# Stacking the query parts by nine SBUF-to-SBUF transfers in place of a round trip through DRAM

## The chip, the cores and the metric

The kernel runs on one core of a Trainium2 chip. The metric is the device time of one execution in microseconds (us). Matrix products run on TensorE (PE), elementwise work on VectorE (DVE), ScalarE (ACT) and GpSimd (POOL). SyncE (SP) issues the DMAs, which 16 DMA engines carry out.

## The reference

A decoder block on `x` of 4 batches x 512 positions x 128 channels, and a context of 4 x 154 x 96:

```
x = layernorm(x + ssm(x))              # state space model: 16 states per channel, a scan over the 512 positions
x = layernorm(x + cross_attention(x, ctx))     # 16 heads of 8 channels, 154 keys
x = layernorm(x + moe(x))              # 8 experts, the best 2 of each position
```

In the cross attention `q = (x @ q_w + q_b)` and `k = ctx @ k_w + k_b` are split into 16 heads of 8, `softmax(q k^T / sqrt(8))` weighs the values, and `@ proj_w + proj_b` follows.

## The kernel before

Channels lie on the partitions and the 512 positions of a batch along the free dimension. The work is a software pipeline over the four batches. In one step the scan of batch p (stage 1), the cross attention of batch b = p - 1 (stage 2) and the experts of batch c = p - 2 (stage 3) run side by side. A planner (`plan`, lines 73 to 176) gives each task a due time within a step of 66 units and sorts; each engine then walks its own list in that order (`run_steps`, line 336), and semaphores join the lists. Nothing is reordered at run time: an engine that waits for one task holds up all behind it. For SP this order is the order of the DMA issues too.

The part that the change touches is how the queries come to TensorE. To keep the products of q and k exact enough in bf16, q (`qf`, 128 channels x 512 positions) is split into three bf16 parts: ACT casts part 0 (`first`, line 524), POOL subtracts it (`rest`, line 455), ACT casts part 1 (`second`, line 528), POOL subtracts again for part 2 (`third`, line 459). The parts are `qp[0]` to `qp[2]`, each 128 rows of 1 KB; row d * 16 + h holds channel d of head h.

The score product wants another layout: `qs` has, for each head, 72 rows: the 8 channels of part 0 three times, then those of part 1 three times, then part 2's. Against them stand the three parts of k in `ks`, so that one product over 72 rows sums all nine pairs of parts. In `qs` a row is a partition of 16 heads x 512 positions, 16 KB. Rows 96 to 98 hold the parts of the negated maximum (`m0`, `m1`, line 403, transfers from `nmp`, 8 rows of 1 KB to one row).

Before the change SP does this in two steps: `q_store` (line 394) writes part j to the DRAM tensor `q_parts`, when that part is ready, and `q_stack` (line 399) reads it back into the 24 rows of `qs` of this part, with a source that repeats three times. All three stacks are issued behind the three stores. `k_stack` (line 387) does the same for k and is issued earlier; it also waits until the attention of the batch before has read `qs` and `ks` for the last time (`st_mm`).

The reader is task `mx` (line 831): PE multiplies the stacked rows tile by tile, three heads at a time, and DVE takes maxima (line 685). The first `mx` of a batch waits for `k_stacked` and `q_stacked` (line 824). Behind it in PE's list come the experts' products of batch c (lines 894 to 902), and behind DVE's first maximum its part of the splitting of the expert weights (line 746), the gates (line 750) and the scan (lines 630 to 643). SP's next DMA behind the stacks is a broadcast of B and C rows for the scan (`bcb`, line 373, 1 MB on 128 rows).

Of the kernel before, what the change touches and what calls it, by code (L numbers as in the profile page):

```python
# [6 lines left out]
HEADS, HD = 16, 8  # L7
# [32 lines left out]
N_ST = len(ST_ITEMS)  # L40
# [12 lines left out]
STEP = 66  # L53
# [8 lines left out]
LN0_AT, K_AT, Q_AT, V_AT, RES_AT = 61.3, 47, 67.2, 11.5, 6.7  # L62
# [10 lines left out]
def plan():  # L73
# [3 lines left out]
    def add(stage, at, engine, name, i=0):  # L77
        if stage == 1 and at >= STEP:
            stage, at = 2, at - STEP
        tasks.append((at, len(tasks), engine, stage, name, i))  # L80
# [41 lines left out]


    add(1, K_AT + 5, "sp", "k_store")
    for j in range(3):
        add(2, Q_AT - STEP + 2.5 + j, "sp", "q_store", j)
    add(2, Q_AT - STEP + 1, "sp", "k_stack")
    for j in range(3):
        add(2, Q_AT - STEP + (4.5, 5.5, 6.5)[j], "sp", "q_stack", j)
    add(2, V_AT - 2, "pe", "v")  # L130
    add(2, V_AT, "dve", "v")
    add(2, RES_AT, "act", "res")
# [44 lines left out]


PLAN = plan()


def decoder_block(nc, xT, ctxT, wpack, bc_dram, k_dram, q_dram, out):
# [4 lines left out]
    with ctx:  # L187
        def sb(name, shape, dt=F32):
            return ctx.enter_context(nc.sbuf_tensor(name, shape, dt))

        def sem(name):
            return ctx.enter_context(nc.semaphore(name))
# [38 lines left out]
        qp = [sb(f"qp{j}", [128, L], BF16) for j in range(3)]  # L231
        ks = sb("ks", [KS, HEADS, 128 + MPAD], BF16)
        qs = sb("qs", [KS, HEADS, L], BF16)
# [45 lines left out]
        def sems(names):  # L279
            return [sem(n) for n in names.split()]  # L280
# [4 lines left out]
        consts_set, sel_set, inv_done, zeroed, parts_zeroed, q_zeroed, ones_set = sems(  # L285
            "consts_set sel_set inv_done zeroed parts_zeroed q_zeroed ones_set")
# [16 lines left out]
        first, rest, second, third = [{w_: sem(f"{n}_{w_}") for w_ in "kqm"} for n in ("first", "rest", "second", "third")]  # L303
        for d in (first, rest, second, third):
            d["m0"] = d["m1"] = d["m"]
        k_stored, k_stacked, q_stacked, m_stacked = sems("k_stored k_stacked q_stacked m_stacked")
        q_stored = [sem(f"q_stored{j}") for j in range(3)]
        sc_mm, mx_done, mt_mm, nmf_done = sems("sc_mm mx_done mt_mm nmf_done")
        st_mm, p_done, pv_mm, lden_done, rden_done, o_done, pj_mm, s2_done = sems(
            "st_mm p_done pv_mm lden_done rden_done o_done pj_mm s2_done")  # L310
# [6 lines left out]
        def nth(batch, i=0, per_batch=1):  # L317

            return batch * per_batch + i + 1

        def nth_part(batch, what):

            return nth(batch, int(what[1]), 2) if what[0] == "m" else nth(batch)

        def wait_earlier(eng, what, batch, i, per_batch, lag):


            value = batch * per_batch + i + 1 - lag
            if not isinstance(batch, int) or value > 0:
                eng.wait_ge(what, value)  # L330
# [5 lines left out]
        def run_steps(walk, fori):  # L336

            walk(0, None, None)
            walk(1, 0, None)
            with fori(0, B - 2) as c:  # L340
                walk(c + 2, c + 1, c)
            walk(None, B - 1, B - 2)
            walk(None, None, B - 1)

        def step_tasks(engine, p, b, c):

            batch = {0: p if isinstance(p, int) and p == 0 else None, 1: p, 2: b, 3: c, 4: None}
            return [(name, i, batch[stage], batch[stage + 1]) for stage, name, i in PLAN[engine] if batch[stage] is not None]
# [3 lines left out]
        @block.sync  # L352
        def _(sp):
            first_cols, split = cols["eye3"][0], cols["q_w"][0]
            sp.dma_start(W[:, 0:first_cols], wpack[:, 0:first_cols]).then_inc(w0_loaded, 16)
            sp.dma_start(xall[:, 0, :], xT[:, 0, :]).then_inc(x0_loaded, 16)
            sp.dma_start(W[:, first_cols:split], wpack[:, first_cols:split]).then_inc(w1_loaded, 16)
            sp.dma_start(xall[:, 1:B, :], xT[:, 1:B, :]).then_inc(xr_loaded, 16)
            sp.dma_start(call[:, :, :], ctxT).then_inc(c_loaded, 16)
            sp.dma_start(W[:, split:WC], wpack[:, split:WC]).then_inc(w2_loaded, 16)  # L360
            parts_of = {"first": first, "second": second, "third": third}

            def walk(p, b, c):
                for t, i, batch, before in step_tasks("sp", p, b, c):
                    if t == "bc":
                        sp.wait_ge(bcf_done, nth(i))
                        sp.dma_start(bc_dram[i, :, :].rearrange("k (r t) -> (k r) t", t=L), bcf[:, i % 2, :]).then_inc(bc_stored[i], 16)
                    elif t == "bcast":

                        if isinstance(p, int) and i == 0:  # L370
                            sp.wait_ge(bc_stored[p], 16)
                        wait_earlier(sp, hc_done, p, 2 * i + 1, N, 2 * N_BC)
                        sp.dma_start(bcb[:, i % N_BC, :, :].rearrange("q r t -> q (r t)"),
                                     bc_dram[bass.ds(p, 1), i, :].to_broadcast([128, 4 * L])).then_inc(bc_landed[i % N_BC], 16)
                    elif t == "out":
                        sp.wait_ge(ln_done[2], nth(c))
                        sp.dma_start(out[bass.ds(c, 1), :, :], x3[:, bass.ds(c, 1), :]).then_inc(stored, 16)
                    elif t == "k_stack":
                        if isinstance(b, int) and b == 0 and i == 0:
                            sp.wait_ge(ones_set, 17)  # L380
                            sp.wait_ge(q_zeroed, 1)


                        sp.wait_ge(k_stored, nth(b, 15, 16))
                        if c is not None:
                            sp.wait_ge(st_mm, nth(c, N_ST - 1, N_ST))
                        sp.dma_start(ks[0:9 * HD, :, :].rearrange("r h m -> r (h m)"),
                                     k_dram[bass.ds(b, 1), :, :].rearrange("o (r h) m -> o r (h m)", h=HEADS).partition_broadcast(3)).then_inc(k_stacked, 16)
                    elif t == "k_store":
                        sp.wait_ge(third["k"], nth(p))  # L390
                        sp.dma_start(k_dram[bass.ds(p, 1), :, :].rearrange("o (j q) m -> q (o j) m", j=3), kpall[:, :, :]).then_inc(k_stored, 16)
                    elif t == "q_store":
                        sp.wait_ge((first, second, third)[i]["q"], nth(b))
                        sp.dma_start(q_dram[bass.ds(b, 1), i, :, :], qp[i][:, :]).then_inc(q_stored[i], 16)
                    elif t == "q_stack":
                        sp.wait_ge(q_stored[i], nth(b, 15, 16))
                        src = q_dram[bass.ds(b, 1), i, :, :].rearrange("o (d h) t -> o d (h t)", h=HEADS)
                        rows = slice(i * 3 * HD, (i + 1) * 3 * HD)
                        sp.dma_start(qs[rows, :, :].rearrange("r h t -> r (h t)"), src.partition_broadcast(3)).then_inc(q_stacked, 16)
                    elif i in ("m0", "m1"):  # L400
                        j, half = ("first", "second", "third").index(t), int(i[1])
                        sp.wait_ge(parts_of[t]["m"], nth(b, half, 2))
                        sp.dma_start(qs[MAXROW + j:MAXROW + j + 1, half * HH:(half + 1) * HH, :], nmp[j][:, :]).then_inc(m_stacked, 16)
                    else:
                        assert False, t

            run_steps(walk, sp.Fori)
            sp.wait_ge(stored, 16 * B)

# [56 lines left out]
        def _(act):  # L466
# [8 lines left out]
            def walk(p, b, c):  # L475
                if p is None or not isinstance(p, int) or p:
                    nc.scalar.preload_act_table_set("natural_log_exp_and_others")
                for t, i, batch, before in step_tasks("act", p, b, c):
# [35 lines left out]
                    elif t == "first":  # L514
# [4 lines left out]
                            act.wait_ge(m_stacked, nth(b, 47, 96))  # L519

                        if i in ("k", "q") and before is not None:
                            act.wait_ge(k_stored if i == "k" else q_stored[0], nth(before, 15, 16))
                        act.wait_ge(whole_done, nth_part(batch, i))
                        nc.scalar.copy(parts[0], whole).then_inc(first[i], 1)  # L524
                    elif t == "second":
# [234 lines left out]
        def _(pe):  # L760
# [11 lines left out]
            def walk(p, b, c):  # L772
                for t, i, batch, before in step_tasks("pe", p, b, c):
# [45 lines left out]
                    elif t == "mx":  # L819

                        tile, h0, h1 = MX_ITEMS[i]
                        if i == 0:
                            pe.wait_ge(q_zeroed, 1)
                            pe.wait_ge(q_stacked, nth(b, 47, 48))
                            pe.wait_ge(k_stacked, nth(b, 15, 16))

                            if c is not None:
                                pe.wait_ge(nmf_done, nth(c, 1, 2))
# [11 lines left out]
                    elif t == "st":  # L840

                        r, s = ST_ITEMS[i]
# [15 lines left out]
                        else:  # L858
                            h = 4 * r + s - 1
                            last = mm(psS[2][:, :], ks[:, h, 0:128], qs[:, h, :], start=True, stop=True)  # L860
                        last.then_inc(st_mm, 1)
                    elif t == "pv":
                        r, s = ST_ITEMS[i]
                        g, k = divmod(i, N_ST // 2)
# [39 lines left out]
                    else:  # L904
                        assert False, t

            run_steps(walk, pe.Fori)


# [58 lines left out]
```

## Time and profile before

| | us |
|---|---|
| median of 3 runs | 576.11 |
| lowest and highest | 575.48, 577.22 |
| span of the profiled execution | 576.3 |
| busy: PE, DVE, ACT, POOL | 332.0, 380.0, 202.7, 230.2 |
| granted TensorE clock, mean | 0.753 of full speed |

The profile is of one execution, and its own time is 576.3 us, its span; it and the median agree to 0.2 us. The span is the time from the first to the last instruction. The page gives the busy time of each engine, the chain of work that ended last (each step followed back to what released it), and the groups of instructions by line. A window is a stretch of the span, with the busy time of each engine in it, the granted clock, and the DMA share: the mean busy share of 16 DMA engines, so that 0.19 is three engines busy throughout. In a timeline row the bracket at the end is the idle time of the engine before the instruction and what ended it.

### The profile page before, as it was taken

Reading aid. Unit: us, or ns where it says so; the run is one execution under the profiler, and the core shown is the slowest. Engines: PE = TensorE matmul, PEld = TensorE weight load, DVE = VectorE, ACT = ScalarE, POOL = GpSimd, SP = SyncE. Lnnn points to the kernel's source line nnn. Section 1 sums busy time; section 2 is a strip of 40 time slices with the busy share of each in tenths; the row PEclk is TensorE's granted clock in tenths of the full one; section 3 lists DMA queues with packets and bytes.
Section 4 is the critical chain, followed back from the end, with each engine's and each line's share of the span. In section 5 each row is a group of like instructions: output and inputs, shape, how many; then the busy total and the mean of one; then the engine's idle time right before and its main releaser. Section 6 shows DMA issues by size and latency. Waiting matters only on the chain.

```text
span 576.3 us, 4046 instructions
## 1 busy us (share of the span) xinstructions
PE 332.0 (58%) x960; PEld 130.7 (23%) x960; DVE 380.0 (66%) x586; ACT 202.7 (35%) x322; POOL 230.2 (40%) x159
## 2 busy tenths in 40 slices
PE   5420245105756855386666751956938718987785
PEld 0000001002312312243222220422313304432331
DVE  4799992908988766397989482898996415711222
ACT  3640042400225366021353572032533620465423
POOL 3486761801867644023496252063674100110000
PEclk9665575555588887596997966698879866999679
DMA  7643035230320623120211713022200110000000
GB/s 219 286 155 124 22 107 223 59 114 42 117 74 1 234 102 127 47 73 3 108 58 36 291 48 132 2 75 73 75 18 29 36 78 0 3 20 0 0 1 18
DMA packets 10561, 46.53 MB, mean 81 GB/s; under 512 B 2768, under 2 KB 4752, under 8 KB 6032
## 3 DMA queue, kind: packets, MB, share of 16 engines
q1 hardware_dynamic: 10544, 46.34, 21.7%
q8 instruction: 6, 0.10, 0.1%
q14 instruction: 11, 0.09, 0.1%
HBM read 42.76 MB, written 3.38 MB: 80 GB/s over the span
## 4 chain that ended last, share of the span: by engine, by line
PE 28%; DVE 25%; issue 23%; DMA 9%; POOL 8%; ACT 5%; SPq 1%; DVEq 1%; POOLq 0%; ACTq 0%
DVE hst L635 12%; DMA qs<-q_parts 6%; DVE bbar L630 5%; PE psM L902 5%; PE psU L889 4%; PE psS L831 3%; DVE hc L643 3%; POOL hpair L442 2%; PE psH L871 2%; DVE mx L685 2%; PE psU L871 2%; POOL ub L436 2%; PE psG L899 2%; POOL hpair L446 1%; PE psY L792 1%
## 5 line engine op out<-in xcount | busy, mean ns | idle before, releaser
L442 POOL TENSOR_TENSOR hpair<-hc 128x512 f32<-128x512 f32 x32 | 47.0, 1469 | 173.1 <-DVE hc L643 173.1
L436 POOL TENSOR_TENSOR ub<-bcb,xcur 128x512 f32<-128x512 f32 x64 | 99.7, 1574 | 39.1 <-DVE xcur L625 28.2
L635 DVE TENSOR_TENSOR_SCAN hst<-abar,bbar 128x512 f32<-128x512 f32 x64 | 109.2, 1706 | 0.2
L685 DVE TENSOR_REDUCE mx<-psS 128x3 f32<-128x462 f32 (+1 forms) x96 | 53.2, 580 | 62.8 <-PE psS L831 61.5
L831 PE MATMUL psS<-ks,qs 72*128 72x154 bf16 x256 | 39.9, 287 | 91.7 <-issue 39.8
L630 DVE SCALAR_TENSOR_TENSOR bbar<-abar,ub 128x512 f32<-128x512 f32 x64 | 84.6, 1322 | 8.1 <-ACT abar L504 5.9
L533 ACT ACTIVATE pt<-psS 128x512 f32<-128x512 f32 x80 | 47.6, 595 | 82.8 <-PE psS L860 45.0
L792 PE MATMUL psY<-hpair,W 128*128 128x512 f32 x32 | 26.2, 913 | 73.7 <-POOL hpair L446 73.7
L643 DVE SCALAR_TENSOR_TENSOR hc<-hst,rA,bcb 128x512 f32<-128x512 f32 x64 | 58.5, 914 | 0.1
L831 PEld LDWEIGHTS psS<-ks,qs 72*128 72x128 bf16 x256 | 24.9, 118 | 134.0 <-issue 89.3
L563 ACT ACTIVATE gl<-psU,W 128x512 f32<-128x512 f32 x32 | 22.0, 686 | 91.1 <-PE psU L889 90.9
L889 PE MATMUL psU<-x,W 128*128 128x512 f32 x64 | 45.7, 804 | 1.7 <-ACT gl L563 1.5
L504 ACT ACTIVATE abar<-dt,W 128x512 f32<-128x512 f32 x64 | 43.4, 713 | 7.2 <-DVE xcur L625 4.0
L902 PE MATMUL psM<-gl,W 128*128 128x512 f32 x64 | 40.9, 726 | 0.0
L871 PE MATMUL psU<-pt,vp 128*128 128x512 f32 x64 | 36.5, 656 | 0.0
L871 PE MATMUL psH<-pt,vp 128*128 128x512 f32 x64 | 36.2, 659 | 0.0
L446 POOL TENSOR_TENSOR hpair<-hpair 128x512 f32<-128x512 f32 x16 | 34.3, 2141 | 1.3
L455 POOL TENSOR_TENSOR bcf<-bcf,nmp 8x512 f32<-8x512 f32 x8 | 12.2, 1521 | 50.3 <-ACT nmp L524 50.3
L860 PE MATMUL psS<-qs,ks 99*128 99x512 bf16 x64 | 27.1, 423 | 8.4 <-ACT pt L533 8.4
L750 DVE TENSOR_TENSOR gl<-gl,psG 128x512 f32<-128x512 f32 x32 | 21.8, 681 | 15.2 <-PE psG L899 15.2
L792 PEld LDWEIGHTS psY<-hpair,W 128*128 128x128 f32 x32 | 6.8, 257 | 84.9 <-POOL hpair L446 74.9
L524 ACT CAST nmp<-bcf 8x512 bf16<-8x512 f32 x8 | 4.9, 613 | 42.3 <-DVE bcf L693 42.3
(133 smaller groups left out, 440.4 us busy)
## 6 DMA issues: line engine op xcount, KB each, us to landing
bcb<-bc_rows SPq DMA_DIRECT2D x32, 1024.0 KB, 4.9
qs<-q_parts SPq DMA_DIRECT2D x12, 384.0 KB
q_parts<-qp SPq DMA_DIRECT2D x12, 128.0 KB, 1.7
ks<-k_parts SPq DMA_DIRECT2D x4, 360.0 KB
W<-in_pack SPq DMA_DIRECT2D x1, 1417.5 KB, 10.0
out_T<-dtall SPq DMA_DIRECT2D x4, 256.0 KB, 2.0
xall<-in_xT SPq DMA_DIRECT2D x1, 768.0 KB, 6.9
k_parts<-kpall SPq DMA_DIRECT2D x4, 120.0 KB, 2.0
```

Of the source, the lines that this page charges most:

```text
L436: pool.tensor_tensor(ub[:, i % 4, :], bcb[:, k % N_BC, r, :], xcur[:, :], ALU.mult).then_inc(u_done, 1)
L442: pool.tensor_tensor(hpair[:, i % 2, :], hc[:, 2 * i % 4, :], hc[:, (2 * i + 1) % 4, :], ALU.add).then_inc(pair_done, 1)
L504: nc.scalar.activation(abar[:, i % N_ABAR, :], dt[:, :], ACT.Exp, scale=w("A", at=i, n=1)).then_inc(a_done, 1)
L533: nc.scalar.activation(pt[:, i % 3, :], psS[2][:, :], ACT.Exp).then_inc(p_done, 1)
L630: nc.vector.scalar_tensor_tensor(out=bbar[:, i % 2, :], in0=abar[:, i % N_ABAR, :], scalar=-1.0, in1=ub[:, i % 4, :], op0=ALU.add, op1=ALU ...
L635: nc.vector.tensor_tensor_scan(hst[:, i % 2, :], abar[:, i % N_ABAR, :], bbar[:, i % 2, :], 0.0, ALU.mult, ALU.add).then_inc(h_done, 1)
L643: nc.vector.scalar_tensor_tensor(out=hc[:, i % 4, :], in0=hst[:, i % 2, :], scalar=rA[:, i:i + 1], in1=bcb[:, k % N_BC, 2 + r, :], op0=ALU ...
L685: nc.vector.tensor_reduce(mx[:, tile, h0:h1], psS[i % 2][:, 0:(h1 - h0) * MC].rearrange("p (h m) -> p h m", m=MC), AX.X, ALU.max).then_inc ...
L831: last = mm(psS[i % 2][:, (h - h0) * MC:(h - h0 + 1) * MC], qs[0:9 * HD, h, tile * 128:(tile + 1) * 128], ks[0:9 * HD, h, 0:MC], start=Tru ...
L871: mm(psH[g][:, :], vals, pt[:, i % 3, :], start=(k == 0), stop=(k == N_ST // 2 - 1)).then_inc(pv_mm, 1)
L889: mm(psU[:, :], w("e_win", at=i * D, n=D), x2[:, :], start=True, stop=True).then_inc(up_mm, 1)
L902: mm(psM[:, :], w("e_wout", at=i * D, n=D), gl[:, i % N_GL, :], start=False, stop=(i == E - 1)).then_inc(dn_mm, 1)
```

## The change

The stores to DRAM go. Each `q_stack` task now issues three transfers straight from `qp[i]` to eight rows of `qs` each, as soon as part i is ready. The tasks are due where the stores were. There is a semaphore for each part, which reaches 48 when its three copies have landed; PE waits for all three, and ACT's next `first` of q waits for the copies of part 0 in place of its store. The wait for `st_mm` is written again before the first transfer.

```diff
-    for j in range(3):
-        add(2, Q_AT - STEP + 2.5 + j, "sp", "q_store", j)
     add(2, Q_AT - STEP + 1, "sp", "k_stack")
     for j in range(3):
-        add(2, Q_AT - STEP + (4.5, 5.5, 6.5)[j], "sp", "q_stack", j)
+        add(2, Q_AT - STEP + (2.5, 3.5, 4.5)[j], "sp", "q_stack", j)
...
-                    elif t == "q_store":
+                    elif t == "q_stack":
+                        if isinstance(b, int) and b == 0 and i == 0:
+                            sp.wait_ge(q_zeroed, 1)
                         sp.wait_ge((first, second, third)[i]["q"], nth(b))
-                        sp.dma_start(q_dram[bass.ds(b, 1), i, :, :], qp[i][:, :]).then_inc(q_stored[i], 16)
-                    elif t == "q_stack":
-                        sp.wait_ge(q_stored[i], nth(b, 15, 16))
-                        src = q_dram[bass.ds(b, 1), i, :, :].rearrange("o (d h) t -> o d (h t)", h=HEADS)
-                        rows = slice(i * 3 * HD, (i + 1) * 3 * HD)
-                        sp.dma_start(qs[rows, :, :].rearrange("r h t -> r (h t)"), src.partition_broadcast(3)).then_inc(q_stacked, 16)
+                        if c is not None and i == 0:
+                            sp.wait_ge(st_mm, nth(c, N_ST - 1, N_ST))
+                        for copy in range(3):
+                            row = (3 * i + copy) * HD
+                            sp.dma_start(qs[row:row + HD, :, :], qp[i][:, :]).then_inc(q_stacked[i], 16)
...
-                            act.wait_ge(k_stored if i == "k" else q_stored[0], nth(before, 15, 16))
+                            act.wait_ge(k_stored if i == "k" else q_stacked[0], nth(before, 15, 16) if i == "k" else nth(before, 47, 48))
...
-                            pe.wait_ge(q_stacked, nth(b, 47, 48))
+                            for j in range(3):
+                                pe.wait_ge(q_stacked[j], nth(b, 47, 48))
                             pe.wait_ge(k_stacked, nth(b, 15, 16))
```

## Rows read from the trace of the kernel before

**Rows 1.** The page's chain that ended last: shares of the span by engine, by line.
```profile
PE 28%; DVE 25%; issue 23%; DMA 9%; POOL 8%; ACT 5%; SPq 1%; DVEq 1%; POOLq 0%; ACTq 0%
DVE hst L635 12%; DMA qs<-q_parts 6%; DVE bbar L630 5%; PE psM L902 5%; PE psU L889 4%; PE psS L831 3%; DVE hc L643 3%; POOL hpair L442 2%; PE psH L871 2%; DVE mx L685 2%; PE psU L871 2%; POOL ub L436 2%; PE psG L899 2%; POOL hpair L446 1%;
```

**Rows 2.** The chain in order of time, second batch: start us, us, what.
```profile
220.62 17.77 DMA qs<-q_parts
```

**Rows 3.** A window in that batch's stack, with the columns' names.
```profile
core 0: us, PE busy (x) PEld busy (x) DVE busy (x) ACT busy (x) POOL busy (x), PEclk, DMA share, GB/s
229.00:238.50 9.50, 0.00 (x0) 0.00 (x0) 0.00 (x0) 0.00 (x0) 0.00 (x0) 0.55 0.19 77
```

**Rows 4.** Timeline, second batch: start us, us, engine, line, what, [idle before <-releaser].
```profile
228.38 0.62 ACT L554 CAST wr<-z 8x512 bf16<-8x512 f32 x1
238.60 0.95 PE L831 MATMUL psS<-ks,qs 72*128 72x154 bf16 x6 [12.93 <-DMA qs<-q_parts]
239.20 0.64 DVE L685 TENSOR_REDUCE mx<-psS 128x3 f32<-128x462 f32 x1 [11.48 <-PE psS L831]
239.87 0.68 DVE L746 TENSOR_TENSOR ws<-z,wr 8x512 bf16<-8x512 f32 x1
```

**Rows 5.** Timeline: the first score product and maximum of the other batches.
```profile
129.87 0.93 PE L831 MATMUL psS<-ks,qs 72*128 72x154 bf16 x6 [27.54 <-issue]
130.45 1.94 DVE L685 TENSOR_REDUCE mx<-psS 128x3 f32<-128x462 f32 x3 [15.72 <-PE psS L831]
...
359.58 0.95 PE L831 MATMUL psS<-ks,qs 72*128 72x154 bf16 x6 [12.04 <-DMA qs<-q_parts]
360.18 0.64 DVE L685 TENSOR_REDUCE mx<-psS 128x3 f32<-128x462 f32 x1 [11.04 <-PE psS L831]
...
476.25 0.93 PE L831 MATMUL psS<-ks,qs 72*128 72x154 bf16 x6 [12.23 <-issue]
476.84 0.64 DVE L685 TENSOR_REDUCE mx<-psS 128x3 f32<-128x462 f32 x1 [12.35 <-PE psS L831]
```

**Rows 6.** Windows with DMA alone, or around one store (214.5); columns as above.
```profile
350.50:351.50 1.00, 0.00 (x0) 0.00 (x0) 0.00 (x0) 0.00 (x0) 0.00 (x0) 0.50 0.25 82
352.00:358.00 6.00, 0.00 (x0) 0.00 (x0) 0.00 (x0) 0.00 (x0) 0.00 (x0) 0.50 0.19 79
463.50:475.50 12.00, 0.52 (x2) 0.00 (x0) 0.68 (x1) 2.20 (x4) 0.00 (x0) 0.58 0.19 82
214.50:215.50 1.00, 0.00 (x0) 0.00 (x0) 1.00 (x2) 0.86 (x2) 1.00 (x1) 0.50 0.39 131
```

**Rows 7.** Line 403's issues (duration ns min/median/max), and one in the chain.
```profile
L403 SPq DMA_DIRECT2D qs<-nmp x24: 621/635/731, 145.1 to 513.5; - x24
...
150.14 1.90 DMA qs<-nmp
```

**Rows 8.** Timeline of SP: three stores each (L394), and a broadcast (L373).
```profile
102.80 6.99 SPq L394 DMA_DIRECT2D q_parts<-qp  x3
...
213.68 4.62 SPq L394 DMA_DIRECT2D q_parts<-qp  x3
224.71 0.36 SPq L373 DMA_DIRECT2D bcb<-bc_rows  x1
...
335.11 4.61 SPq L394 DMA_DIRECT2D q_parts<-qp  x3
...
455.08 3.45 SPq L394 DMA_DIRECT2D q_parts<-qp  x3
```

**Rows 9.** The broadcasts issued from 213 to 265 us, and GpSimd's first instruction after.
```profile
DMA to landing us min/median/max: 4.7/10.4/16.1
...
254.62 1.26 POOL L442 TENSOR_TENSOR hpair<-hc 128x512 f32<-128x512 f32 x1 [25.77 <-DVE hc L643]
```

More of the change, by code:

```diff
@@ L305, in decoder_block @@
             d["m0"] = d["m1"] = d["m"]
-        k_stored, k_stacked, q_stacked, m_stacked = sems("k_stored k_stacked q_stacked m_stacked")
-        q_stored = [sem(f"q_stored{j}") for j in range(3)]
+        k_stored, k_stacked, m_stacked = sems("k_stored k_stacked m_stacked")
+        q_stacked = [sem(f"q_stacked{j}") for j in range(3)]
         sc_mm, mx_done, mt_mm, nmf_done = sems("sc_mm mx_done mt_mm nmf_done")
```

## The prediction

> **What bounds the kernel now.** I read the page's chain of waits first. One DMA stands in it, the transfer that stacks the query parts, with 6% of a 576.3 us span [rows 1]; everything else is compute spread over many lines. So I looked at where that DMA stands. The kernel makes four such stacks, one per batch. In the second batch it is 17.77 us long [rows 2], and in the window behind the last compute instruction nothing at all is busy on any of the five engines for 9.5 us: DMA alone works, at a share of 0.19 of its 16 engines, which is three engines [rows 3]. PE, the first to need the stacked rows, starts the score products at 238.60, and VectorE, idle 11.48 us, follows at 239.20 [rows 4]. The other batches look the same: VectorE idles 15.72, 11.04 and 12.35 us before its first maximum [rows 5]. The sum is 50.6 us, and that is all there is to win here.
>
> **Removed.** Three stores to DRAM per batch and three loads of 384 KB from it. The stores are cheap. Each load runs on three engines, since one copy of eight rows is one engine's work; three engines move 79 to 82 GB/s in the windows 352 to 358 and 463.5 to 475.5 [rows 6], 27 GB/s each at best, so 3 x 393 kB take 14.4 to 15 us plus start and disturbance by a broadcast.
>
> **Added.** Nine transfers of 128 KB, each from 128 rows to eight adjacent rows, in pieces of 1 KB. The first three start one step earlier, as soon as part 0 of the split is ready, and no longer wait for the last part. Issues: the trace has an SBUF-to-SBUF transfer to few rows, `qs<-nmp`, at 635 ns [rows 7]. With a wait around it that is 0.73 us, 2.2 us for a group of three. The last group is issued by about 220.2 in the second batch, well before the broadcast that is next on SP, at 224.71 [rows 8]; nothing behind SP gets later. The same transfer shows 1.90 us from issue to landing for 8 KB [rows 7], so I take 1.8 us from issue to first data and 0.2 us from landing to PE.
>
> The nine queue on the same engines, so the stack of a batch is complete at (issue of the first) + 1.8 + 9x + 0.2, with x the time of one transfer, as long as x is above roughly 1.2. The first issues take the place of the first stores, at 102.80, 213.68, 335.11 and 455.08 [rows 8]. PE now starts at 129.87, 238.60, 359.58 and 476.25 [rows 4, 5]. So the present way takes 27.07, 24.92, 24.47 and 21.17 us, mean 24.4, and the change is even at x = (24.4 - 2.0) / 9 = 2.49 us. Everything hangs on x, which the trace doesn't show directly.
>
> **Bounds of x.** Below: with an engine per destination row, eight engines, at the pace of an undisturbed 128 KB transfer of 1 KB pieces. In that window 131 kB took a share of 0.39 of 16 engines for 1 us, 21 GB/s per engine [rows 6], so x = 131 / (8 x 21) = 0.78 us. Above: if eight adjacent rows had only one way into SBUF, at the 27 GB/s of one engine, x = 4.8 us.
>
> Is there a way in that transfers share? One window says so. At 350.5 to 351.5 the share is 0.25, four engines, but they move 82 GB/s, no more than three engines do alone [rows 6]. The fourth engine, one of the broadcast's, brought next to nothing: it and one stacking engine halved each other. Before the change the three stacking engines write rows that are 8 apart and don't meet. After it, eight engines write eight adjacent rows at once. The sharing lasts some 2 us, in which a halved stacking engine (a row of 16 KB at 13 GB/s, 1.2 us, instead of 0.6) gets through two to three rows, not eight. I therefore estimate that a way serves about four adjacent rows, that eight rows have two, and x = 131 / (2 x 27) = 2.4 us if each transfer drains before the next. Some overlap is likely, because an engine that gets ahead writes the next eight rows through other ways, and because a write can be under way while the next piece is read. I take 2.25, nearer to the row that shows the sharing than to the free pace.
>
> The Trainium skill, page "SBUF — State Buffer", section "Door 1: The DMA port swizzle (why [64,N] ≈ [32,N])", has this as a rule: DMA bandwidth goes by how many of 16 ports the partitions reach, and four successive partitions share one; eight aligned rows reach two. By that page alone, with 27 GB/s a port, one transfer costs 2.4 us and the kernel comes to 573 us. The halved pair of engines agrees with it.
>
> **The sum.** With x = 2.25 a stack takes 1.8 + 20.25 + 0.2 = 22.25 us from its first issue. PE starts at 125.05, 235.93, 357.36 and 477.33, so the batches change by -4.8, -2.7, -2.2 and +1.1 us, together -8.6. In the last batch the split is done faster (its first store to its first load take 3.5 us, against 7.0 in the first), so less of the queue is hidden under it and the batch loses. VectorE and PE both sit idle across all these shifts, so each passes through one to one. 576.3 - 8.6 = 568 us. The profiled execution's span stands 0.2 us above the median of the runs, 576.11, so no correction is made.
>
> Costed at nothing: PE's two more waits at the first score product (they are over by the time the last one falls, under 0.1 us each), the DRAM traffic gone, and the broadcast issued at 224.71. Half of its engines will find nine stack transfers ahead of it; before, it took 16.1 us to land for the same reason [rows 9]. It will land near 239 again, and its reader is far away: GpSimd's first instruction after the stack starts at 254.62 after an idle of 25.77 us [rows 9]. If that cover went, it would cost a few us a batch. The granted clock is 0.50 at the end of these idle stretches [rows 6]; as they are only shortened by some us, I expect no other clock behind them.
>
> **Rivals.** A, no shared way counts (chance 0.15, and 0.12 more for values between A and the forecast). For it: in 1 KB pieces a write may be buffered, and the halved pair was seen on pieces of 8 and 16 KB. Against it: nine times 64 KB per way is far more than a few pieces. Then x is 0.78 to 1.2, the stack is there at about 222.5, and VectorE runs on without a break. Its next bound is the weights' split: ScalarE ends it at 229.00, where the subtraction that waits for it now runs at 239.87 [rows 4], 10.9 us saved, 0.6 less than VectorE's idle time. All batches: 15.7 + 11.5 + 11.0 + 12.4 - 3 x 0.6 = 48.8 us, 527.5 us. In between, x = 1.7 gives 17.3 us a stack, savings of 9.8, 7.6, 7.2 and 3.9, and 548 us. The Trainium skill, "DMA: Bandwidth & Descriptors", section "Where 436 GB/s comes from", says that for SBUF to SBUF the fabric of all ports binds; by it alone nine transfers take 2.7 us, which is rival A.
>
> B, slower: the shared way also handles small pieces one at a time, at the pace that a single engine has with them, 21 GB/s in place of 27. Then x = 131 / (2 x 21) = 3.1 us, a stack takes 29.9 us, and the batches lose 2.8, 5.0, 5.4 and 8.7: 598 us. It decides from x = 2.49 on. For it: 1 KB pieces do run at 21, not 27 GB/s [rows 6]. Against it: with four engines on a way one can fill the gaps of another. Chance 0.15. A single way for all eight rows (x = 4.8, some 660 us) gets 0.02; the present three-engine loads would then have met each other more.
>
> C, even: engines in lockstep, x = 2.4 to 2.5, savings of 0 to 3 us: 573 to 576. Chance 0.14.
>
> The forecast (x 1.8 to 2.35, 552 to 571 us) gets 0.42. Its own range is 552 to 574. The measurement tells changes from about 0.3%, 1.7 us, so faster is 0.42 + 0.15 + 0.12 and 0.03 of C, 0.72; same is the rest of C, 0.11; slower is B and the single way, 0.17. For 8 in 10 the range must reach to A below and just past C: 526 to 580.
>
> **What would show it.** The share in the stack's windows should be near 0.5 (eight engines) with about 55 to 60 GB/s, not 0.19 with 79; with A it would be some 165 GB/s. PE's first score product should stand 22 us behind the first `qs<-qp` issue in every batch. The last batch should be no earlier than before, counted from its own first issue. VectorE's idle before its first maximum should still be about 11, 9, 9 and 13 us; under A it is gone. I am wrong if the delay from issue to PE differs much between batches, for then it isn't a queue of nine equal terms.

## The result, and the profile after

| | before | after |
|---|---|---|
| median us | 576.66 (4 runs) | 572.61 (4 runs, 572.22 to 573.61) |
| ratio | | 0.9924, 95% interval 0.9895 to 0.9952 |
| span of the profiled execution, us | 576.3 | 571.0 |
| busy DVE, PE, us | 380.0, 332.0 | 380.7, 339.4 |

The kernel is faster by 4.05 us, 0.76%, and the interval lies wholly below 1. The forecast was 568 us, a gain of 8.6, so about half of the gain came. The profiled execution of the changed kernel took 572.81 us at a span of 571.0, so 1.8 us lie around the span. I had set the span of before equal to its time, and that was wrong: by this difference, that execution took about 578.1, and one of the four runs before is 578.15.

The page's chain that ended last, by engine and by line, of the changed kernel. It answers to [rows 1]: the transfer now called `qs<-qp` has 11% of it where it had 6%, since the chain now names the wait for the stack in all four batches, where it named it in two.

```profile
DVE 26%; PE 25%; issue 19%; DMA 14%; POOL 9%; ACT 4%; SPq 3%; DVEq 1%; POOLq 0%; ACTq 0%
...
DVE hst L634 12%; DMA qs<-qp 11%; DVE bbar L629 6%; PE psM L902 4%; PE psU L889 3%; POOL ub L435 3%; PE psS L831 3%; SPq L398 2%; PE psU L871 2%; DVE hc L642 2%; POOL hpair L441 2%; DVE mx L684 2%; PE psG L899 2%; POOL hpair L445 2%; PE psH
```

Timeline rows of the changed kernel, the four batches: the nine issues on SP (start, us from the first to the end of the last), PE's first score product and VectorE's first maximum, with their idle time. They answer to [rows 4, 5, 8].

```profile
102.26 8.87 SPq L398 DMA_DIRECT2D qs<-qp  x9
125.25 0.93 PE L831 MATMUL psS<-ks,qs 72*128 72x154 bf16 x6 [23.51 <-DMA qs<-qp]
125.83 1.94 DVE L684 TENSOR_REDUCE mx<-psS 128x3 f32<-128x462 f32 x3 [11.71 <-PE psS L831]
...
209.19 6.98 SPq L398 DMA_DIRECT2D qs<-qp  x9
231.79 0.95 PE L831 MATMUL psS<-ks,qs 72*128 72x154 bf16 x6 [10.01 <-DMA qs<-qp]
232.39 0.64 DVE L684 TENSOR_REDUCE mx<-psS 128x3 f32<-128x462 f32 x1 [9.01 <-PE psS L831]
...
329.33 6.69 SPq L398 DMA_DIRECT2D qs<-qp  x9
352.11 0.95 PE L831 MATMUL psS<-ks,qs 72*128 72x154 bf16 x6 [10.31 <-DMA qs<-qp]
352.71 0.64 DVE L684 TENSOR_REDUCE mx<-psS 128x3 f32<-128x462 f32 x1 [9.18 <-PE psS L831]
...
448.29 5.96 SPq L398 DMA_DIRECT2D qs<-qp  x9
470.49 0.93 PE L831 MATMUL psS<-ks,qs 72*128 72x154 bf16 x6 [13.55 <-DMA qs<-qp]
471.07 0.64 DVE L684 TENSOR_REDUCE mx<-psS 128x3 f32<-128x462 f32 x1 [13.41 <-PE psS L831]
```

The way from the first issue to PE is 22.99, 22.60, 22.78 and 22.20 us, the same in all batches within 0.8 us, where it was 27.07, 24.92, 24.47 and 21.17 from the first store. So the stacks give 4.1, 2.3 and 1.7 us and take 1.0, together 7.1 us. VectorE still waits for each.

Windows of the changed kernel inside the stacks, columns as in [rows 3]. They answer to the windows of [rows 6] with a share of 0.19 and 79 to 82 GB/s: more engines are at work and they move less. The last row has the broadcast beside the stack.

```profile
212.00:220.00 8.00, 6.91 (x24) 3.90 (x25) 5.79 (x27) 5.23 (x9) 2.67 (x2) 0.50 0.58 61
332.00:340.00 8.00, 6.78 (x25) 3.87 (x26) 5.79 (x27) 5.35 (x10) 2.72 (x2) 0.52 0.58 59
452.00:469.00 17.00, 4.93 (x19) 1.67 (x17) 3.74 (x28) 4.54 (x8) 0.00 (x0) 0.60 0.56 58
222.00:228.00 6.00, 0.00 (x0) 0.00 (x0) 1.35 (x3) 1.74 (x3) 2.51 (x2) 0.63 1.10 136
```

Between the stacks nothing changed in the program. These are the stretches from PE's first product to the next first issue (or the end), second to fourth batch, of the kernel before:

```profile
238.60:335.11 96.51, 67.41 (x206) 27.07 (x206) 79.09 (x89) 34.73 (x57) 47.41 (x32) 0.87 0.22 85
...
359.58:455.08 95.50, 67.32 (x206) 27.72 (x206) 77.33 (x86) 33.81 (x55) 39.68 (x28) 0.84 0.12 42
...
476.25:576.30 100.05, 81.58 (x248) 33.34 (x248) 34.81 (x75) 38.66 (x59) 4.59 (x4) 0.86 0.02 6
```

and of the kernel after:

```profile
231.79:329.33 97.54, 70.33 (x206) 28.22 (x206) 78.90 (x89) 34.66 (x57) 47.60 (x31) 0.83 0.22 86
352.11:448.29 96.18, 69.31 (x206) 27.97 (x206) 75.91 (x86) 34.02 (x55) 43.32 (x28) 0.83 0.12 44
470.49:571.00 100.51, 83.05 (x248) 32.93 (x248) 34.81 (x75) 38.65 (x59) 4.58 (x4) 0.82 0.02 6
```

They are 1.0, 0.7 and 0.5 us longer, with PE busy 2.9, 2.0 and 1.5 us longer at a lower granted clock; the stretch behind the first stack is 0.1 us longer and the one before it 0.5 shorter. 7.1 - 1.0 - 0.7 - 0.5 - 0.1 + 0.5 = 5.3 us, the difference of the spans.

### The profile page after: what moved, and what is told of

Read it like the earlier page. It is cut to its first block, busy times and chain, and to the rows that moved or that the text cites. A ratio compares the mean times of both kernels' runs of the same rounds, so it can differ in the third digit from the quotient of the medians.

```text
span 571.0 us, 4048 instructions
## 1 busy us (share of the span) xinstructions
PE 339.4 (59%) x960; PEld 131.7 (23%) x960; DVE 380.7 (67%) x586; ACT 203.0 (36%) x322; POOL 230.9 (40%) x159
## 4 chain that ended last, share of the span: by engine, by line
DVE 26%; PE 25%; issue 19%; DMA 14%; POOL 9%; ACT 4%; SPq 3%; DVEq 1%; POOLq 0%; ACTq 0%
DVE hst L634 12%; DMA qs<-qp 11%; DVE bbar L629 6%; PE psM L902 4%; PE psU L889 3%; POOL ub L435 3%; PE psS L831 3%; SPq L398 2%; PE psU L871 2%; DVE hc L642 2%; POOL hpair L441 2%; DVE mx L684 2%; PE psG L899 2%; POOL hpair L445 2%; PE psH L871 2%
## 5 line engine op out<-in xcount | busy, mean ns | idle before, releaser
L791 PE MATMUL psY<-hpair,W 128*128 128x512 f32 x32 | 29.0, 1004 | 71.2 <-POOL hpair L445 71.2
L562 ACT ACTIVATE gl<-psU,W 128x512 f32<-128x512 f32 x32 | 21.9, 686 | 86.1 <-PE psU L889 86.0
L871 PE MATMUL psH<-pt,vp 128*128 128x512 f32 x64 | 39.4, 711 | 0.0
L902 PE MATMUL psM<-gl,W 128*128 128x512 f32 x64 | 38.7, 689 | 0.0
L749 DVE TENSOR_TENSOR gl<-gl,psG 128x512 f32<-128x512 f32 x32 | 21.8, 682 | 14.2 <-PE psG L899 14.2
```

The source lines that it names most:

```text
L871: mm(psH[g][:, :], vals, pt[:, i % 3, :], start=(k == 0), stop=(k == N_ST // 2 - 1)).then_inc(pv_mm, 1)
L902: mm(psM[:, :], w("e_wout", at=i * D, n=D), gl[:, i % N_GL, :], start=False, stop=(i == E - 1)).then_inc(dn_mm, 1)
```

## The experiments

The theory: about four adjacent rows share one way into SBUF (the on-chip memory; a row is one of its partitions), which passes 27 GB/s; eight adjacent rows have two. As in the prediction, x is the time of one of the nine transfers. The main rival: the pace is set on the other side, by reading SBUF in 1 KB pieces or by the engines. The kernels with an interval have four runs and the others one; the kernel before took 579.2, 577.3 and 578.0 us on the chips of the three groups, so that times of different groups can be compared to some 2 us only; "a stack" is the time from the first issue of `qs<-...` to PE's first product, read from each trace. The line numbers shift by a few with each edit.

**Control.** For the kernels with other rows k must be stacked in other rows too, which nine loads of eight rows do. The control has these loads and unchanged rows.

```diff
+def rows_of(m):
+    return slice(m * HD, (m + 1) * HD)
...
-                        sp.dma_start(ks[0:9 * HD, :, :].rearrange("r h m -> r (h m)"),
-                                     k_dram[bass.ds(b, 1), :, :].rearrange("o (r h) m -> o r (h m)", h=HEADS).partition_broadcast(3)).then_inc(k_stacked, 16)
+                        for copy in range(9):
+                            sp.dma_start(ks[rows_of(copy), :, :].rearrange("r h m -> r (h m)"),
+                                         k_dram[bass.ds(b, 1), (copy % 3) * D:(copy % 3 + 1) * D, :].rearrange("o (r h) m -> (o r) (h m)", h=HEADS)).then_inc(k_stacked, 16)
...
-                            row = (3 * i + copy) * HD
-                            sp.dma_start(qs[row:row + HD, :, :], qp[i][:, :]).then_inc(q_stacked[i], 16)
+                            sp.dma_start(qs[rows_of(3 * i + copy), :, :], qp[i][:, :]).then_inc(q_stacked[i], 16)
...
-                            pe.wait_ge(k_stacked, nth(b, 15, 16))
+                            pe.wait_ge(k_stacked, nth(b, 143, 144))
```

> Control for the two spread kernels: rows as in the changed kernel, but k stacked by nine loads of eight rows in place of one of 72. Both theories: k is stacked well before q, nothing changes against the changed kernel: 569 to 573 us, a stack still 22.6 us from first issue to PE. If the k loads matter it shows here.

574.11 us, span 572.3; stacks of 22.2, 22.9, 22.9 and 22.3 us. This is one run, 1.3 us more of span than the changed kernel; the k loads don't touch the stack.

**Rows nine apart.** The same with one line changed:

```diff
-    return slice(m * HD, (m + 1) * HD)
+    return slice(m, 9 * HD, 9)
```

> The nine transfers stay, with the same sources and 1 KB pieces, but the eight rows of a copy are spread: copy m writes rows m, m+9, ... m+63 instead of 8m to 8m+7 (the k rows are stacked to match, by nine loads of their own). Theory (ways in: about four adjacent destination rows share one way of 27 GB/s): eight spread rows have a way each, x falls from 2.29 us to 0.78 to 1.2, the stack is there when PE and VectorE arrive. VectorE's idle of 11.7, 9.0, 9.2 and 13.4 us before its first maximum goes, but for 0.6 us in three batches: 571 - 41.5 = 529.5 us, 526 to 536. Rival (the rate is set by reading SBUF, by the 1 KB pieces or by the engines themselves): x stays at 2.29 us, 569 to 573 us.

529.36 us (528.21 to 529.51), ratio 0.9138, interval 0.9112 to 0.9164. Sources, pieces and engines are the same as in the control; only where the rows land differs. The rival is out. Timeline rows of this kernel, first batch: VectorE's idle is down to 0.73 us. Of the 12.0 us from first issue to PE, 8.9 pass until the last of the nine is issued, which waits for part 2. In the last batch, where VectorE waits 1.28 us, the way is 10.3 us; with the delay of 2.0 us, x is at most 0.92. In the two between VectorE doesn't wait.

```profile
102.61 8.89 SPq L403 DMA_DIRECT2D qs<-qp  x9
114.64 0.93 PE L836 MATMUL psS<-ks,qs 72*128 72x154 bf16 x6 [12.54 <-DMA qs<-qp]
115.22 1.94 DVE L689 TENSOR_REDUCE mx<-psS 128x3 f32<-128x462 f32 x3 [0.73 <-PE psS L836]
```

Windows of this kernel inside two stacks: 155 GB/s at a share of 0.5, against 58 to 61 at 0.56 to 0.58 above. Spread over eight engines that is 19 GB/s each, near the 21 of an undisturbed transfer in 1 KB pieces [rows 6], so here the engines set the pace.

```profile
201.00:208.00 7.00, 4.33 (x16) 3.07 (x20) 4.96 (x18) 6.22 (x10) 3.53 (x3) 0.50 0.50 155
312.00:319.00 7.00, 5.16 (x21) 3.52 (x22) 4.86 (x24) 5.89 (x9) 2.72 (x2) 0.50 0.49 155
```

This is also the version that beats both kernels, by 8.6% against before. What the change left unused lies in the choice of the rows.

**Rows two apart, and eight apart.** These ask how wide a way is.

```diff
-    return slice(m * HD, (m + 1) * HD)
+    return slice(64, 72) if m == 8 else slice(16 * (m // 2) + m % 2, 16 * (m // 2 + 1), 2)   # two apart
...
+    return slice(64, 72) if m == 8 else slice(m, 64, 8)                                      # eight apart
```

> As the spread rows of the run before, but only half as far: copies 2g and 2g+1 write the even and the odd rows of 16 adjacent rows, copy 8 stays on eight adjacent ones. Theory with ways of four adjacent rows: 16 adjacent rows have four ways, so eight transfers take 1.2 us each and the last 2.3; a stack takes 1.8 + 12 + 0.2 = 14 us from its first issue instead of 22.6, 8 to 8.8 us less per batch: about 537 us, 533 to 543. If a way were eight rows or two rows wide, a step of two would give 2.3 us or no limit at all: 571 or 530. Rival (reading or pieces): 569 to 573.

> As the kernel with rows nine apart, but eight apart: copy m writes m, m+8, ... m+56, copy 8 rows 64 to 71. Asks for rows 32 apart once more. If they share a way, each transfer has four ways with two engines on each, as with a step of two: 15.3 us a stack, about 541 us. If only neighbours of four share one, eight ways: as with nine apart, 528 to 532 us (the last transfer, on eight adjacent rows, adds 1.5 us). Rival (reading): 571.

Two apart: 541.88 us, stacks of 16.6, 15.4, 15.3 and 14.9. Eight apart: 545.45 us, stacks of 16.8, 15.8, 15.8 and 15.4. Timeline rows of the second batch, first of the two-apart kernel, then of the other:

```profile
201.86 6.56 SPq L403 DMA_DIRECT2D qs<-qp  x9
217.22 0.95 PE L836 MATMUL psS<-ks,qs 72*128 72x154 bf16 x6 [2.78 <-DMA qs<-qp]
```

```profile
203.37 6.51 SPq L403 DMA_DIRECT2D qs<-qp  x9
219.17 0.95 PE L836 MATMUL psS<-ks,qs 72*128 72x154 bf16 x6 [3.21 <-DMA qs<-qp]
```

A window inside a stack, columns as above, of the two-apart kernel and of the other:

```profile
204.00:211.00 7.00, 5.25 (x21) 3.57 (x22) 4.86 (x24) 5.80 (x9) 2.73 (x2) 0.50 0.55 107
```

```profile
205.00:212.00 7.00, 4.74 (x21) 3.09 (x21) 4.92 (x21) 6.08 (x10) 3.12 (x3) 0.50 0.56 109
```

Both are near what four ways with two engines each were expected to give, with stacks 1.5 and 0.6 us longer in the mean than the 14 and 15.3 us put. The rate says the same: 58 to 61 GB/s over two ways, 107 to 109 over four. A way eight rows wide would have left the two-apart kernel near 571 us, one of two rows would have brought it to 530; 541.88 is the width of four. Eight rows that are eight apart would have eight ways if only neighbours shared one; they have no more than rows two apart. That is what follows if rows 32 apart share a way, which the next run asks from another side. The Trainium skill, "SBUF — State Buffer", section "Door 1: The DMA port swizzle (why [64,N] ≈ [32,N])", has this as its rule, down to the sentence that +32 stays on the same port; these two runs agree with it.

**Same way next in the queue.** Adjacent rows again, but neighbours in the queue write blocks 32 rows apart.

```diff
-    return slice(m * HD, (m + 1) * HD)
+    at = (0, 4, 1, 5, 2, 6, 3, 7, 8)[m] * HD
+    return slice(at, at + HD)
```

> As the control with adjacent rows, but the transfers are ordered so that neighbours in the queue write blocks 32 rows apart (row blocks 0, 32, 8, 40, 16, 48, 24, 56, 64). Theory: x was 2.29 and not 2.4 to 2.46 because an engine that is ahead already writes through the next transfer's ways; if rows 32 apart share a way, that is lost for every second transfer: a stack takes 23 to 24.3 us instead of 22.6, 573 to 580 us. If rows 32 apart have different ways, nothing changes: 22.6 us. Rival (reading limits): 22.6 us.

575.42 us, stacks of 23.2, 23.1, 24.0 and 23.6, mean 23.5 against the control's 22.6. The order of the queue matters by 0.9 us a stack, as overlap across transfers wants it. There is one run of each, but all four stacks here are longer than all four there. In this order four of the eight pairs of neighbours in the queue would share their ways; if rows 32 apart had ways of their own, nothing should have changed. With the two kernels before, that is enough to say that rows 32 apart share a way.

**DRAM kept, nine loads.** The kernel before, with each load of 24 rows cut into three of eight adjacent rows.

```diff
-                        rows = slice(i * 3 * HD, (i + 1) * 3 * HD)
-                        sp.dma_start(qs[rows, :, :].rearrange("r h t -> r (h t)"), src.partition_broadcast(3)).then_inc(q_stacked, 16)
+                        for copy in range(3):
+                            row = (3 * i + copy) * HD
+                            sp.dma_start(qs[row:row + HD, :, :].rearrange("r h t -> r (h t)"), src.rearrange("o d f -> (o d) f")).then_inc(q_stacked, 16)
...
-                            pe.wait_ge(q_stacked, nth(b, 47, 48))
+                            pe.wait_ge(q_stacked, nth(b, 143, 144))
```

> The kernel before with its stores to DRAM kept, and each load of 24 rows replaced by three loads of eight adjacent rows (16 KB pieces from DRAM). Theory (ways in): the source and the size of the pieces don't matter, x is 2.3 to 2.4 us again, and the queue starts only with the first load: PE's first product comes 2 + 21.2 + 0.2 us behind it, 3.4, 3.6, 3.8 and 5.7 us later than before: about 593 us, 588 to 597. Rival (SBUF reads or small pieces limit): eight engines at 27 GB/s, x = 0.63 us, the nine issues at 0.73 us govern, some 40 us are saved: 533 to 540.

580.23 us; from the first load to PE 18.8, 19.6, 20.9 and 20.2 us. Neither number came: 1.95 us a load, not 2.35, and far from 0.63. The ways limit these loads too, but the theory that source and size of the pieces don't matter failed: 16 KB pieces use the ways better, 67 GB/s. Whether that is overlap was asked by the same order as in the run before, with `rows_of` as there and k's nine loads as in the control:

> Nine loads from DRAM with 16 KB pieces to eight adjacent rows, which took 19.9 us from the first load to PE (1.95 us each), now in the order in which neighbours in the queue write blocks 32 rows apart. Theory: with large pieces an engine is a whole piece ahead of the slowest and writes through the next transfer's two ways, which is why these loads beat 2.4 us; with the same ways next that is lost in half of the pairs: 21 to 23 us from the first load to PE, 583 to 591. Rival (large pieces use a way better than 27 GB/s by themselves): 19.9 us again, 578 to 582.

589.09 us; 21.8, 21.5, 21.9 and 21.8 us from the first load to PE, 1.9 more than in the usual order. At 2.4 us a load the nine would take 4.0 us more than they do at 1.95; this order takes back 1.9 of them. It has the same ways next in only four of the eight pairs; if the others would lose as much (an estimate, 3.7 us in all), overlap is nearly the whole difference. Timeline rows of the second batch in the usual order, then in this one:

```profile
216.94 3.31 SPq L400 DMA_DIRECT2D qs<-q_parts  x9
...
236.53 0.95 PE L832 MATMUL psS<-ks,qs 72*128 72x154 bf16 x6 [11.74 <-DMA qs<-q_parts]
```

```profile
219.87 3.33 SPq L406 DMA_DIRECT2D qs<-q_parts  x9
241.33 0.95 PE L838 MATMUL psS<-ks,qs 72*128 72x154 bf16 x6 [13.71 <-DMA qs<-q_parts]
```

**Twelve transfers.** The changed kernel with a fourth copy of each part, to rows 72 to 95, where k is zero.

```diff
-                        for copy in range(3):
-                            row = (3 * i + copy) * HD
+                        for copy in range(4):
+                            row = (9 + i) * HD if copy == 3 else (3 * i + copy) * HD
...
-                                pe.wait_ge(q_stacked[j], nth(b, 47, 48))
+                                pe.wait_ge(q_stacked[j], nth(b, 63, 64))
```

> The changed kernel with a fourth copy of each part, to eight adjacent rows of their own (72 to 95, which meet zeros in the product), and PE waits for all twelve. Theory: the stack is a queue of equal terms, so three more transfers of 2.29 us each move PE's first product from 22.6 to 29.5 us behind the first issue, and all four shifts pass to the end one to one: 571.0 + 4 x 6.9 = 598.5 us, 595 to 602. Rival (a fixed cost, such as a late semaphore or the start of a batch of transfers, makes up a good part of the 22.6 us): less than 5 us a stack more, under 591.

597.83 us, span 596.0, 25.0 above the changed kernel's; stacks of 29.2, 28.3, 28.9 and 28.8 us. Three more transfers cost 6.15 us, 2.05 each, and four times 6.15 is 24.6: the shifts pass to the end one to one, to 0.4 us. Timeline rows, second batch:

```profile
215.45 10.40 SPq L398 DMA_DIRECT2D qs<-qp  x12
...
243.75 0.95 PE L831 MATMUL psS<-ks,qs 72*128 72x154 bf16 x6 [16.03 <-DMA qs<-qp]
```

By these two kernels alone a stack is 4.2 + 9 x 2.05; with my 2.0 us of delay it is 2.0 + 9 x 2.29. The split between the two terms is open, since the added transfers write rows that the others don't.

**What the DRAM trip itself costs.** DRAM kept, nine loads, rows nine apart, which is the run "DRAM kept, nine loads" with the `rows_of` of "Rows nine apart" and k's nine loads as in the control:

> What the round trip through DRAM is worth by itself: the kernel before with its stores, nine loads of eight rows each, and the rows spread nine apart as in the fast spread kernel. Theory (only the ways in count): a load has eight ways, x about 0.6 us, and PE could start 2 + 5.5 + 0.2 us behind the first load, at about 117.5, 224.8, 346 and 466.8. VectorE comes there at 114.7, 227.7, 349 and 464.5, so the trip costs 2 to 3 us in the first and in the last batch and nothing in the two between: 4 to 6 us above the spread kernel without DRAM, 531 to 537 us. Rival (the trip through DRAM is itself the bound): near the kernel before, above 560 us.

543.32 us (542.61 to 544.16), ratio 0.9408, interval 0.9384 to 0.9432. The trip costs 14 us against 529.36, not 4 to 6. The two kernels ran on different chips, but VectorE's idle time says the same: 6.00, 2.81, 2.34 and 4.17 us here, against 0.73 and 1.28 in the first and the last batch there and none between, 13.3 us in all. PE starts 10.3, 11.6, 11.1 and 9.5 us behind the first load, not 7.7. Nine issues take 6.0 to 6.7 us on SP, and what the rest is I didn't test. Timeline rows, second batch:

```profile
203.46 4.60 SPq L400 DMA_DIRECT2D q_parts<-qp  x3
208.16 6.66 SPq L405 DMA_DIRECT2D qs<-q_parts  x9
219.72 0.95 PE L837 MATMUL psS<-ks,qs 72*128 72x154 bf16 x6 [3.63 <-DMA qs<-q_parts]
```

**The smallest edit.** Why were there only three engines before? Here the three copies of a channel go to three adjacent rows, so the copy is the inner step of the transfer and the channel the outer one; k's load is cut into three that give its rows the same order.

```diff
-                        sp.dma_start(ks[0:9 * HD, :, :].rearrange("r h m -> r (h m)"),
-                                     k_dram[bass.ds(b, 1), :, :].rearrange("o (r h) m -> o r (h m)", h=HEADS).partition_broadcast(3)).then_inc(k_stacked, 16)
+                        kd = k_dram[bass.ds(b, 1), :, :].rearrange("o (c r h) m -> r (o c) (h m)", c=3, h=HEADS)
+                        for part in range(3):
+                            sp.dma_start(ks[part * 24:(part + 1) * 24, :, :].rearrange("r h m -> r (h m)"), kd).then_inc(k_stacked, 16)
...
-                        src = q_dram[bass.ds(b, 1), i, :, :].rearrange("o (d h) t -> o d (h t)", h=HEADS)
+                        src = q_dram[bass.ds(b, 1), i, :, :].rearrange("o (d h) t -> (o d) (h t)", h=HEADS)
...
-                        sp.dma_start(qs[rows, :, :].rearrange("r h t -> r (h t)"), src.partition_broadcast(3)).then_inc(q_stacked, 16)
+                        sp.dma_start(qs[rows, :, :].rearrange("r h t -> r (h t)"), src.unsqueeze(1).to_broadcast([HD, 3, HEADS * L])).then_inc(q_stacked, 16)
...
-                            pe.wait_ge(k_stacked, nth(b, 15, 16))
+                            pe.wait_ge(k_stacked, nth(b, 47, 48))
```

> The smallest edit of the kernel before: stores and three loads of 24 rows as they were, but the three copies are the innermost row step (row 24i + 3r + c) in place of the outermost, and k's rows follow. Theory: before, only three engines carried a load, one per copy; now eight do, one per channel, and at any time they write rows three apart, which reach about six ways: 393 kB in 2.4 to 3.3 us. Three loads end 10 to 12 us behind the first: PE at 120 to 122, 227 to 229, 348 to 350 and 469 to 471; saved against before 8 to 10, 10.5, 10 and 5 to 7: about 540 us, 536 to 546. Rival (the DRAM side or the source repeated three times limits, not the engines): unchanged, 573 to 580.

548.46 us (546.78 to 550.75), ratio 0.9514, interval 0.9481 to 0.9548, a little above the range. From the first load to PE 11.7, 12.2, 12.0 and 10.7 us, for the same 24 rows and the same bytes from DRAM. Inside the last stack the share is 0.45, seven to eight engines, with 131 GB/s, where it was 0.19 with 82 [rows 6]. The outermost step of three had held each load to three engines. The Trainium skill, "DMA: Bandwidth & Descriptors", section "Rules for kernel authors", says that a leading broadcast of c copies confines a DMA to at most c engines; the share of 0.19 before and this run agree. Timeline rows, second batch:

```profile
209.65 2.33 SPq L400 DMA_DIRECT2D qs<-q_parts  x3
221.83 0.95 PE L832 MATMUL psS<-ks,qs 72*128 72x154 bf16 x6 [4.45 <-DMA qs<-q_parts]
```

and the window inside the last stack:

```profile
436.00:444.00 8.00, 3.31 (x8) 0.85 (x7) 2.54 (x21) 3.54 (x6) 0.00 (x0) 0.71 0.45 131
```

## Why the prediction was right, and where it was off

- **Where the time was.** Right. The four waits for the stack were all there was to win: with spread rows the kernel takes 49.9 us less than the kernel before on the same chip (529.36 against 579.21), where the prediction had 48.8 for all idle gone. The span less VectorE's four idle times is 525.5 to 529.4 us in all twelve kernels (525.7 before, 527.7 after), while the spans run from 527.5 to 596.0.
- **The limit.** Right, and shown: the same transfers to rows nine apart run at 155 instead of 58 to 61 GB/s, to four ways at 107 to 109. It was read from one window in which four engines moved no more than three [rows 6]. The two adjacent blocks of four rows passed 29 to 30 GB/s each, a little over the 27 put.
- **The size of x.** 2.25 us put, 2.29 measured with the delay as put, and a stack of 22.25 against 22.6 us. With twelve transfers the slope alone was 2.05 us, so x and the delay are only known together. The overlap across transfers, for which x was set below 2.4, is there: 0.9 us a stack with small pieces, 1.9 with large ones, with half of the pairs in the queue made to meet.
- **The form of the sum.** Right: equal stacks in all batches, and a last batch that loses, 1.0 us against 1.1 put. The batches moved by -4.1, -2.3, -1.7 and +1.0, put were -4.8, -2.7, -2.2 and +1.1.
- **VectorE's idle.** Put at about 11, 9, 9 and 13 us, measured 11.7, 9.0, 9.2 and 13.4. Share and rate of the windows: put near 0.5 and 55 to 60, measured 0.56 to 0.58 and 58 to 61.
- **Mis-sized.** The time lies in the forecast's own range (552 to 574) near its upper end, but the gain is half of the forecast: 4.05 us of 8.6. Three things make up the 4.6 that are missing. First, 1.5 us: the gain at the stacks was 7.1 us, for x and the delay. Second, 1.8 us: of these 7.1, 5.3 reached the end of the trace, mainly because the stretches between grew by up to 1.0 us each. "Each passes through one to one" holds over all kernels to about 2 us and with twelve transfers to 0.4 us, but single executions of the kernel before differ by 2.7 us themselves (575.48 to 578.15), so that these 1.8 us are not clear of that. The clock goes with them (0.83, 0.83, 0.82 against 0.87, 0.84, 0.86), yet the last stretch took 100.46 us at 0.86 in the kernel with rows eight apart, so I don't call it the cause; it stays open. Third, 1.3 us: the profiled execution of the kernel before was the longest of its four, 1.5 us above their median, and that of the changed kernel 0.2 above its own, so the spans differ by more than the medians. The sum was also written on a span as if it were a time: 576.3 - 8.6 + 1.8 is 569.5 us. That the forecast of 568 fits the median of the four runs before (576.66 - 8.6 = 568.1) is luck.
- **The rivals.** A was what the kernel with rows nine apart does, 529.4 us where 527.5 was put; for adjacent rows it is out. B, small pieces at a lower pace per way, is out: 131 kB in 2.29 us are 57 GB/s, 29 per way, no less than an engine moves alone. C (573 to 576 us, x from 2.4) begins 0.4 us above the measured median, and the forecast's inner band (552 to 571) ends 1.6 us below it. The time is thus nearer to C than to the forecast, while x, at 2.29, is on the forecast's side; in time the two can't be told apart here, and the way from issue to PE in the traces had to decide.
- **The broadcast.** Put to land near 239, it landed at 233.9 (issued at 220.38, 13.5 us), and nothing waited for it: GpSimd's next instruction on such rows (`ub`, from `bcb`) starts at 252.23, behind others of its own.

## What to carry to other kernels

A DMA to few partitions can be held back by the ways into SBUF that its rows reach at one time, and not by its engines: here eight engines moved 58 to 61, 107 to 109 and 155 GB/s over two, four and eight ways. Spread the rows of one transfer over the partitions (here nine apart) where the consumer lets their order be chosen. Look at the outermost step of a transfer too; a broadcast placed there holds it to as many engines as copies. In a trace, a window inside one transfer tells both: share times 16 is about the number of engines, and the rate per engine says whether they hinder each other (7 to 8 GB/s each with adjacent rows, 19 with rows nine apart).

## What the runs showed that was not expected

- A broadcast beside the stack was slow. (One is 1 MB, on 128 rows.) In the window from 222 to 228 of the changed kernel the broadcast and the stack move 136 GB/s together at a share of 1.10; in the kernel before, a broadcast beside three loading engines had 377 (window below, columns as above). With some 60 GB/s for the stack, the broadcast gets under 80. That half of its data queues behind the stack doesn't explain this: the other half has engines that the stack's eight rows don't use, and at the pace of the 348 window (377 GB/s over 16 engines) these 0.5 MB would be through in about 3 us (an estimate), not 6. The rows seem to matter: with nine loads from DRAM, the loads and the broadcast beside them move 131 to 164 GB/s when the loads write adjacent rows, and 283 when they write rows nine apart (the last two fences, each from just before the broadcast's data begins). No run was made for the cause.

```profile
348.00:349.00 1.00, 0.00 (x0) 0.00 (x0) 1.00 (x1) 0.26 (x1) 1.00 (x2) 1.00 0.96 377
```

```profile
224.00:226.00 2.00, 0.79 (x2) 0.00 (x0) 1.94 (x12) 1.40 (x3) 2.00 (x3) 1.00 1.13 164
226.00:228.00 2.00, 0.00 (x0) 0.00 (x0) 0.29 (x1) 1.23 (x2) 1.41 (x1) 0.81 1.01 131
```

```profile
216.00:218.00 2.00, 0.10 (x1) 0.00 (x0) 1.49 (x5) 1.14 (x2) 2.00 (x2) 1.00 0.92 283
```

- The DMA share can stand above what the engines of a transfer allow: 0.56 to 0.58 with eight destination rows, where eight engines would be 0.50, and 0.49 to 0.50 once they don't hinder each other. Perhaps pieces in flight are counted (not shown); above the number of engines the share is no measure of work.
- SP's issues cost differently by form: nine loads of eight adjacent rows of 16 KB were issued in 3.0 to 3.3 us, the same nine loads to rows nine apart in 6.0 to 6.7, and nine transfers of 128 rows into eight in 6.0 to 8.9 with their waits.
